# Attention and ternary feed-forward block on eight cores: w3's results stored by row tile, and transfers, buffers and projection units placed anew

**Profiler page.** How to read it: one execution, slowest core, us unless ns; L and a number is a source line. 1 busy time by engine, 2 the same in 40 slices (tenths; PEclk the granted TensorE clock), 3 DMA queues, 4 the chain that set the end, 5 groups by cost and what they waited for, 6 DMA issues and landing times.

```text
span 2948.5 us, 58713 instructions; the slowest of 8 cores (2903.8 to 2948.5 us)
## 1 busy us (share of the span) xinstructions
PE 2788.8 (95%) x20367; PEld 1663.2 (56%) x20516; DVE 1439.9 (49%) x2666; ACT 1291.4 (44%) x2312; POOL 377.3 (13%) x628
## 2 busy tenths in 40 slices
PE   5999999999999979999999889999999699999999
PEld 2544444444444436666666556666666456666665
DVE  3422222222223245666666556666665456666664
ACT  2537888888878722333333113232322123232321
POOL 1210001000010011111111211111111211111112
PEclk9999999999999989999999999999999899999999
DMA  8486575664574998778786997777777988888865
GB/s 176 113 162 91 80 84 79 81 90 76 76 87 69 140 94 143 132 123 134 124 132 126 189 135 132 125 132 125 132 125 168 137 127 134 129 132 127 133 133 107
DMA packets 142347, 356.23 MB, mean 121 GB/s; under 512 B 30960, under 2 KB 65904, under 8 KB 141680
## 3 DMA queue, kind: packets, MB, share of 16 engines
q0 software_dynamic: 89568, 293.64, 65.5%
q1 hardware_dynamic: 52496, 58.84, 9.1%
HBM read 570.53 MB, written 50.33 MB: 211 GB/s over the span
## 4 chain that ended last, share of the span: by engine, by line
PE 83%; DMA 9%; issue 2%; ACT 2%; SPq 1%; DVE 1%; POOL 0%; another core or an unknown queue 0%; DVEq 0%; ACTq 0%; POOLq 0%
PE PS L488 55%; PE PS L389 14%; PE PS L404 4%; PE PS L420 4%; DMA out<-Rc 3%; PE PS L367 2%; PE PS L338 1%; PE PS L348 1%; DMA out<-AC 1%; SPq L979 1%; DMA Wv<-Wv 1%; DMA xin<-xk 1%; DMA W<-w_d 1%; DMA h_d<-HO 1%; ACT eT L556 1%
## 5 line engine op out<-in xcount | busy, mean ns | idle before, releaser
L575 ACT ACTIVATE Rc<-Rc,cv 128x342 f32<-128x342 f32 (+1 forms) x384 | 222.8, 580 | 971.8 <-DVE Rc L761 971.8
L556 ACT ACTIVATE eT<-PS,p 128x512 bf16<-128x512 f32 x972 | 593.2, 695 | 113.7 <-PE PS L404 104.2
L389 PE MATMUL PS<-XN,W 128*128 128x512 bf16 x1927 | 540.7, 382 | 18.9 <-issue 7.3
L488 PE MATMUL PS<-Bh,W 128*128 128x342 bf16 (+1 forms) x2688 | 406.8, 309 | 6.3 <-DMA W<-w_d 3.2
L488 PE MATMUL PS<-Ah,W 128*128 128x342 bf16 (+1 forms) x2496 | 374.8, 308 | 0.5 <-DMA W<-h1sl 0.4
L488 PEld LDWEIGHTS PS<-Bh,W 128*128 128x128 bf16 x2688 | 262.5, 98 | 140.7 <-issue 7.3
L488 PEld LDWEIGHTS PS<-Ah,W 128*128 128x128 bf16 x2496 | 242.8, 97 | 123.4 <-issue 1.2
L488 PE MATMUL PS<-Bt,W 128*128 128x342 bf16 (+1 forms) x1792 | 285.8, 312 | 24.2 <-DVE W L749 24.2
L488 PE MATMUL PS<-Bt,X 128*128 128x342 bf16 (+1 forms) x1792 | 283.7, 310 | 8.9 <-DVE X L747 8.9
L488 PE MATMUL PS<-At,X 128*128 128x342 bf16 (+1 forms) x1664 | 264.7, 311 | 26.6 <-DVE X L747 26.6
L675 DVE SCALAR_TENSOR_TENSOR TH<-TH,PS 128x512 f32<-128x512 f32 x128 | 87.9, 687 | 399.9 <-ACT TH L536 396.0
(11 more groups left out here) (87 smaller groups left out, 2584.9 us busy)
## 6 DMA issues: line engine op xcount, KB each, us to landing
W<-h1sl POOLq DMA_DIRECT2D x192, 512.0 KB, 7.2
W<-h2sl POOLq DMA_DIRECT2D x192, 512.0 KB, 6.9
W<-w POOLq DMA_DIRECT2D x64, 512.0 KB, 8.6
W<-w_d POOLq DMA_DIRECT2D x48, 512.0 KB, 6.2
xin<-xk SPq DMA_DIRECT2D x32, 512.0 KB, 4.7
w_d<-w3sl POOLq DMA_DIRECT2D x8, 1024.0 KB, 18.0
out<-AC POOLq DMA_DIRECT2D x32, 256.0 KB, 5.3
h_d<-HO SPq DMA_DIRECT2D x64, 85.5 KB
```

The source lines that it names most:

```text
L389: t = e.matmul(bank, W12[j % NW12][:, 0 if kind == "w1" else 1, i, :], own(i, tc), start=(i == 0), stop=(i == 7))
L488: m = e.matmul(bank[:, 0:n], W[r][:, c, :], ops[PRODUCTS[r]][:, c, 0:n], start=(c == 0), stop=(c == 15))
L556: e.activation(eT[(n + k) % 8][:, :], BK[RING[M_OF[n + k] % 4]], AF.Exp, bias=p2[:, h * 32 + kt:h * 32 + kt + 1], scale=0.125).then_inc(s_ ...
L575: e.activation(R_[:, 0:n], R_[:, 0:n], AF.Gelu, bias=0.0, scale=cv[:, c0:c0 + 1]).then_inc(s_ac, 1)
```

**Timings so far.**

| what | value |
|---|---|
| median time, 3 runs | 2949.49 us (2941.84 to 3203.83) |
| time of the profiled execution | 2950.02 us, span 2948.5 us |
| spans of the 8 cores | 2903.8 to 2948.5 us |
| TensorE matmul busy | 2788.8 us (95%) |
| VectorE, ScalarE, GpSimd busy | 49%, 44%, 13% |
| granted TensorE clock, slowest core | 0.982 |
| share of the ending chain: PE, DMA | 83%, 9% |
| w3 result store of 171 KB, issue to landing | 16.8 us median, 32 of them |
| gated-value load of 684 KB, issue to landing | 20.0 and 22.4 us median |

**Computes.**

```python
xn = layernorm(x)                                   # x: (4, 4096, 1024) f32
q, k, v = (split_heads(xn @ W + b) for W, b in ...) # 16 heads of 64
scores = q @ k.T / sqrt(64) + slope[h] * (pos_k - pos_k.T)
ctx = softmax(scores) @ v
attn = ctx @ Wo + bo
h = silu(xn @ w1.T * s1) * (xn @ w2.T * s2)         # 1024 -> 4096
h = gelu(h @ h1.T * s_h1)                           # 4096 -> 4096
h = gelu(h @ h2.T * s_h2)                           # 4096 -> 4096
out = x + attn + h @ w3.T * s3                      # 4096 -> 1024
```

**Patch.**

- Each row tile's two w3 results of one half (c11 with c12, c21 with c22) lie side by side in a row of 684 columns. In the first two passes one accumulating transfer of 342 KB stores a row; in the third each result is stored alone, as before. There are two sets of rows, used in turn.
- w3's weight quarters are issued by SyncE, no longer by GpSimd. The gated values of the next pass are issued by ScalarE, h11 and h21 during the last row tile of h2 and the other two at its end; formerly SyncE issued all four at its end.
- The gated values of the third pass lie without gaps (340 columns) in memory and on the core.
- HO has six tiles instead of eight, HO and AC lie elsewhere, and ScalarE waits for their stores ahead of row tile 2 instead of 0. Three quarters of row tile 1 are loaded after the last w2 product, ahead of the last Wo products.
- At the start, the fourth x tile is loaded before the wait for Wv, ScalarE takes a tile's deviation after its copy and units (first six tiles), and the units of heads 0 to 7 are dealt out over tiles 9 to 17, with an XV copy for each V unit.

```diff
 def tile_units(kt):
-    u = v_units(kt, 1) + v_units(kt, 0)
-    return u + k_units(kt // 4, 1) + k_units(kt // 4, 0) if kt % 4 == 0 else u
+    return v_units(kt, 1) + (k_units(kt // 4, 1) if kt % 4 == 0 else [])
...
-for _i in range(6, NKT):
+for _i in range(2, NKT):
     AFTER[_i] = tile_units(33 - _i)
 AFTER[31] = AFTER[31] + tile_units(1) + tile_units(0)
+for _m in range(9):
+    AFTER[9 + _m] = AFTER[9 + _m] + v_units(31 - _m, 0) + {3: k_units(7, 0), 7: k_units(6, 0), 8: k_units(5, 0)}.get(_m, [])
...
-NHO, NW12 = 8, 5
+NHO, NW12 = 6, 5
...
-    h_d = nc.dram_tensor("h_d", [3, 2, 128, 32, 342], BF16, kind="Internal").ap()
+    h_d = [nc.dram_tensor(f"h_d{p}", [2, 128, 32, HN[p]], BF16, kind="Internal").ap() for p in range(3)]
...
+    R = {k: sb("R" + k, [128, 342], F32, DYN_AT + 1376 * i) for i, k in enumerate(("p1", "u2", "u3"))}
+    ROWS = [[sb(f"ROW{i}{hf}", [128, 684], F32, at) for hf, at in enumerate(two)]
+            for i, two in enumerate(((DYN_AT + 4128, DYN_AT + 6880), (DYN_AT + 21920, TAB_AT + 800)))]
...
     def operands(p, y):
 
-        return SETS[(p + y) % 2]
+        return SETS[(p + y) % 2] if p < 2 else PACKED[(p + y) % 2]
...
     def scalar_program(e):
...
         for i in range(NKT):
-            if i + 3 < NKT:
-                deviation(i + 3)
             e.wait_ge(s_tr, i + 1)
...
+            if 6 <= i < NKT - 3:
+                deviation(i + 3)
...
+            if i < 6:
+                deviation(i + 3)
...
-        for q in range(NHO):
-            e.wait_ge(l_ho[q], 16 * HO_END[1][q])
-        for a in range(8):
-            e.wait_ge(l_ac[a], 16 * AC_CNT[24 + a])
...
             e.copy(R["p1"][:, 0:n], BK[7 * J % 8][:, 0:n]).then_inc(s_p1, 1)
+            if next_pass:
+                load_gated_values(p + 1, ("h11", 1, 0, 0))
+            if J == 2:
+                for q in range(NHO):
+                    e.wait_ge(l_ho[q], 16 * HO_END[1][q])
+                for a in range(8):
+                    e.wait_ge(l_ac[a], 16 * AC_CNT[24 + a])
             for r in range(4):
                 result(J, r)
+                if next_pass and r == 0:
+                    load_gated_values(p + 1, ("h21", 3, 1, 0))
+                elif next_pass and r == 3:
+                    e.wait_ge(s_pr, 7 * J + 7)
+                    load_gated_values(p + 1, ("t1", 0, 0, 1))
+                    load_gated_values(p + 1, ("h22", 2, 1, 1))
...
         def result_used(J, r):
...
+            p, y, j = LAYERS[J]
+            hf = RESULTS[r][2]
+            if y == 2 and j:
+                if 2 * p + j // 2:
+                    e.wait_ge(l_o[hf][j % 2], stored(2 * p + j // 2))
...
     def gpsimd_program(e):
...
+            if FILL[f] == ("w2", 127):
+                e.wait_ge(s_fd, f + 1)
+                for k in ("11", "12", "21"):
+                    load_quarter(k, 1)
...
-                e.dma_start(out[j + 4 * hf][:, TOK[p][t]:TOK[p][t] + HN[p]], R[name][:, 0:HN[p]],
-                            accum_op=ALU.add).then_inc(l_o[r], 16)
+                if p == 2:
+                    e.dma_start(out[j + 4 * hf][:, TOK[p][t]:TOK[p][t] + HN[p]], result_tile(J, name)[:, 0:HN[p]],
+                                accum_op=ALU.add).then_inc(l_o[hf][j % 2], 16)
+                elif r > 1:
+                    e.dma_start(out[j + 4 * hf][:, TOK[p][0]:TOK[p][0] + 2 * HN[p]], ROWS[j % 2][hf][:, :],
+                                accum_op=ALU.add).then_inc(l_o[hf][j % 2], 16)
...
     def sync_program(e):
...
-        for i in range(3):
+        for i in range(4):
             load_x(i)
         e.wait_ge(l_wv[1], 16)
-        load_x(3)
         load_x(4)
...
-        for p in range(2):
-            e.wait_ge(s_pr, 7 * JOF[p, 2, 0])
-            load_gated_values(p + 1)
+
+        def load_narrow_quarter(k, J):
+            _, _, j = LAYERS[J]
+            fo = j + (int(k[0]) - 1) * 4
+            e.wait_ge(l_w3[fo], 16)
+            c = 16 * (int(k[1]) - 1)
+            e.dma_start(QW[k][J % 2][:, :, :], w3_d[fo][:, c:c + 16, :]).then_inc(l_n[k][j % 2], 16)
+
+        for J in [JOF[p, 2, j] - 2 for p in range(3) for j in range(4)]:
+            e.wait_ge(s_pr, 7 * J + 1)
+            e.wait_ge(s_sm, 8 * J + 6)
+            load_narrow_quarter("11", J + 2)
...
```

More of the change, by code:

```diff
@@ L79 @@
 NU = len(UNITS)
-V_DONE = {kt: max(n for n, u in enumerate(UNITS) if u[0] == "V" and u[1] == kt) + 1 for kt in range(NKT)}
+VUNITS = [(n, u[1]) for n, u in enumerate(UNITS) if u[0] == "V"]
+NXV = len(VUNITS)
+XV_OF = {n: q for q, (n, kt) in enumerate(VUNITS)}
+OTHER_HALF_DONE = max(n for n, u in enumerate(UNITS) if (u[1] if u[0] == "V" else 4 * u[2]) > 15) + 1
 BATCHES = [[(qc, P, k) for k in range(kt, min(kt + 2, NKT))]
@@ L232, in build_nc @@
     TH = [sb(f"TH{i}", [128, 512], F32, DYN_AT + 14336 + 2048 * i) for i in range(2)]
[L233 to L236, removed]
+    HO = [sb(f"HO{i}", [128, 512], BF16, XIN_AT + 4096 + 1024 * i) for i in range(NHO)]
+    AC = [sb(f"AC{i}", [128, 512], F32, at)
+          for i, at in enumerate((DYN_AT + 22016, DYN_AT + 24064, 36864, 38912, 40960, 47104, 34816, XIN_AT + 2048))]
     W12 = [sb(f"W12{i}", [128, 2, 8, 128], BF16, at)
-           for i, at in enumerate((32768, 36864, 40960, DYN_AT + 8448, XIN_AT + 5120))]
+           for i, at in enumerate((32768, 36864, 40960, DYN_AT + 8448, XIN_AT))]
     Wo = sb("Wo", [128, 8, 1024], BF16, 49152)
@@ L244, in build_nc @@
         {k: sb("A" + k, [128, 16, 342], BF16, A_SZ * i) for i, k in enumerate(OPS)}]
+    PACKED = [{k: t.rearrange("p c n -> p (c n)")[:, 0:16 * HN[2]].rearrange("p (c n) -> p c n", n=HN[2])
+               for k, t in of.items()} for of in SETS]
     QW = {k: [sb(f"W{k}{i}", [128, 16, 128], BF16, at) for i, at in enumerate(two)] for k, two in (
@@ L250, in build_nc @@
     X2 = sb("X2", [128, 16, 128], BF16, X_AT + 4096)
-    R = {k: sb("R" + k, [128, 342], F32, DYN_AT + 1376 * i)
-         for i, k in enumerate(("p1", "u2", "u3", "c11", "c12", "c21", "c22"))}
-    TF = [sb(f"TF{i}", [128, 342], F32, TAB_AT + 800 + 1376 * i) for i in range(2)]
+    R = {k: sb("R" + k, [128, 342], F32, DYN_AT + 1376 * i) for i, k in enumerate(("p1", "u2", "u3"))}
+    ROWS = [[sb(f"ROW{i}{hf}", [128, 684], F32, at) for hf, at in enumerate(two)]
+            for i, two in enumerate(((DYN_AT + 4128, DYN_AT + 6880), (DYN_AT + 21920, TAB_AT + 800)))]
+    R2 = {}
+    for i, of in enumerate((R, R2)):
+        for hf in range(2):
+            for t in range(2):
+                of[f"c{hf + 1}{t + 1}"] = ROWS[i][hf][:, 342 * t:342 * t + 342]
+    TF = [ROWS[1][1][:, 342 * t:342 * t + 342] for t in range(2)]
     PS2 = [nc.alloc_psum_tensor(f"PS{i}", [128, 1024], F32).ap() for i in range(4)]
@@ L272, in build_nc @@
     l_w3 = [sem(f"l_w3{i}") for i in range(8)]
+    l_n = {k: [sem(f"l_n{k}{i}") for i in range(2)] for k in QW}
     l_q = {k: [sem(f"l_q{k}{i}") for i in range(2)] for k in QW}
-    l_o = [sem(f"l_o{i}") for i in range(4)]
+    l_o = [[sem(f"l_o{hf}_{i}") for i in range(2)] for hf in range(2)]
     s_idf, s_sel, s_idb = sem("s_idf"), sem("s_sel"), sem("s_idb")
@@ L312, in operands, with stored, result_tile @@
     def operands(p, y):
-        return SETS[(p + y) % 2]
-    def arrived(e, k, J):
-        e.wait_ge(l_q[k][J % 2], 16 * (J // 2 + 1))
+        return SETS[(p + y) % 2] if p < 2 else PACKED[(p + y) % 2]
+    def stored(n):
+        return 16 * (n + max(0, n - 4))
+    def result_tile(J, name):
+        _, y, j = LAYERS[J]
+        return R2[name] if y == 2 and j % 2 == 1 and name in R2 else R[name]
+    def arrived(e, k, J):
+        p, y, j = LAYERS[J]
+        if y == 2:
+            e.wait_ge(l_n[k][j % 2], 16 * (2 * p + j // 2 + 1))
+        else:
+            e.wait_ge(l_q[k][J % 2], 16 * (HCNT[J] // 2 + 1))
     def tensor_program(e):
@@ L335, in tensor_program @@
                     e.wait_ge(l_wv[pa // 4], 16)
-                    e.wait_ge(s_xv, 32 - kt)
+                    q = XV_OF[n]
+                    e.wait_ge(s_xv, q + 1)
                     for d in range(8):
-                        t = e.matmul(bank[:, 0:(pb - pa) * 128], XV[kt % 4][:, d, :], Wv[:, d, pa * 128:pb * 128],
+                        t = e.matmul(bank[:, 0:(pb - pa) * 128], XV[q % 4][:, d, :], Wv[:, d, pa * 128:pb * 128],
                                      start=(d == 0), stop=(d == 7))
@@ L570, in result @@
             name, of, hf, t = RESULTS[r]
-            n, R_ = HN[p], R[RESULTS[r][0]]
+            n, R_ = HN[p], result_tile(J, name)
             e.wait_ge(s_cm, 7 * J + of + 1)
@@ L578, in result, with load_gated_values @@
                 e.activation(R_[:, 0:n], R_[:, 0:n], AF.Identity, bias=0.0, scale=cv[:, c0:c0 + 1]).then_inc(s_ac, 1)
-        for q in range(NHO):
-            e.wait_ge(l_ho[q], 16 * HO_END[1][q])
-        for a in range(8):
-            e.wait_ge(l_ac[a], 16 * AC_CNT[24 + a])
+        def load_gated_values(p, what):
+            k, q, hf, t = what
+            for half in range(2):
```

(89 more changed lines are left out.)

**After the run.** Faster: a run takes 3.3% less time than it did.

The changed kernel takes 0.9671 of the time before, with a 95% interval of 0.9625 to 0.9717; on 2949.5 us that is about 2852 us, or 97 us less. The profiled execution took 2854.45 us. (The ratios leave out launches in which the cores of one die ran at a lower clock, so the plain medians beside them are not compared.)

A forecast was written before the change was run, and what follows sets the result against it. TensorE, busy for 95% of the span, was taken as the bound, so only its idle time and slower matmuls could be won: 52 + 15 + 8 = 75 us, and 2949.5 - 75 = 2874 us, range 2846 to 2908 us.

The forecast's parts named there:

- The main cause: Layers: TensorE waits 64.0 us for VectorE's two weight sums, in eleven stalls; two alternating sets of w3 row tiles shorten VectorE's waits.
- three transfers: Old chain: last HO store at the layers' start, w3 result stores at both pass ends, gated-value load before the third pass.
- the named wait: Layers' start: ScalarE waits for the HO stores before its first copy; dropping this should remove the 14.9 us stall.
- the stall of 14.9 us: Layers' start: expected to go once ScalarE no longer waits for the HO stores before its first copy.
- The sum for the layers: Dense layers: 52 us of TensorE's waits for weight sums plus 15 us of clock lost after stalls.
- the predicted 52: Dense layers: 52 of the 64 us TensorE waits for weight sums go; a remainder stays as transfer engines are nearly full.
- the 15 us foreseen: Clock after stalls in the layers: ten stalls gone, about 1.5 us each as an estimate, 15 us more.
- a stall of 12.4 us: Very start: TensorE waits for ScalarE's copy; loading a tile earlier frees it, counted as 8 us because weights and tiles compete.
- The feared way to a slower kernel: Six HO tiles stall filler products, w3 quarters and gated values crowd pass ends: about 2965 us; slower by over 2%: 0.03.

**Why the prediction was right, and where its steps were wrong.**

The prediction was 2874 us with a range of 2846 to 2908 us; the time came out near 2852 us. Direction, size and range held, in part because errors cancelled. On the mean core the layers gave 53 us where 67 were predicted, the very start 14.6 us where 8 were, and the attention stage 15.7 us where the sum had nothing; the slowest core, which is the metric, won 12 us on top.

**The main cause held.** The prediction said that at the ends of the passes VectorE is late with the weight sums because it waits for the stores of w3's results, and that two alternating sets of result tiles end this. The pass ends gave 41.3 us of the 83.8 us that the mean core (the mean over the eight cores) won, the largest share. With the 342 KB transfer kept but one set of result tiles, so that each result again waits for the store of the row tile before, the mean core took 38.4 us longer over the two pass ends and the kernel went back to 0.9855 of the old time, from 0.9671. VectorE then stood still up to 11.7 us at a time for a store, 30.1 us in all at the first pass end, against 2.6 us with two sets, and TensorE's next product came late. So the main cause of the measured gain is the second set of result tiles. In that run the store was a 342 KB one, which starts only when both of its results are done; one set with each result stored alone, as in the old kernel, was not run, so how much of the old loss is this wait alone is not known exactly.

**The other three parts at the pass ends are small once that wait is gone.** Storing each result alone cost 4.4 and 5.0 us; late gated values with gaps cost 1.4 and 6.3 us; w3's weight quarters issued by GpSimd cost nothing (-0.1 and 0.0 us). With the 38.4 us they add up to more than the 41.3 us of the whole; that the wait for the store covers them when it is there is my reading, and no run shows it.

**The old chain was read too briefly.** The prediction named three transfers in it: the HO store, the result stores and the gated values. At the first pass end the old chain also holds 27.4 us of a w3 quarter's load and 15.8 us of an h1 quarter's:

```profile
1646.69 27.38 DMA W<-w_d
1720.28 15.83 DMA W<-h1sl
```

Changing the issuer of the w3 quarters alone did nothing, as said. Ahead of the gated values of the third pass stand 34 us in which SyncE did nothing but issue their loads, whose rows of 680 bytes lay 684 bytes apart. That issuing took 43 to 46 us on cores 1, 2, 5 and 6 and 26 to 31 us on the other four, and on the same four cores the second pass end was longer, 202 against 189 us on average. The agreement is no proof; the slow issuing by SyncE was never put back alone.

**The layers' start: the named wait was one of two.** The prediction expected the stall of 14.9 us to vanish when ScalarE no longer waits for the HO stores before its first copy. It is 7.5 us now, on the slowest core of each kernel, and the stage is 10.5 us shorter on the mean core. Putting that wait back cost 9.0 us, but nearly as much was lost by something the prediction had not counted: the change also copies w3 to memory earlier in the attention stage, and putting these copies back to their old times, the last one just ahead of the layers, cost 8.7 us with the wait still gone. Then the weight quarters of row tile 1 arrive late (a stall of 16.0 us). Without either part alone nearly the whole gain is lost, so each is needed and their costs cannot be added. A third part was not put back alone: in the old kernel GpSimd too waited for the HO stores and asked for row tile 1's weight quarters only at 1101.0 us, where it now asks for three of them at 1030.3 us. The remaining stall of 7.5 us waits for the fourth, asked for at 1044.5 us behind eight stores of AC.

**The sum for the layers, 52 + 15 = 67 us, was near on the slowest core (61 us), but its terms were off.** On the slowest cores of the two profiles TensorE's idle time in the layers fell from 70.9 to 20.9 us, 50 us for the predicted 52: the waits for weight sums went almost entirely (64.0 to 0.9 us), while the waits for weight quarters rose from 6.7 to 20.0 us. The clock gave back less than the 15 us foreseen: matmul groups just behind stalls were about 19 us slower than at full clock before and about 9 us after, 9 to 10 us gained. The stalls fell from 16 to 5, so each one gone gave back some 0.9 us of clock (an estimate from these numbers), not the 1.5 us foreseen, and four of the five left, of 3.1 to 7.5 us, each still have a granted clock of 0.50 in or right behind them.

**The very start was undersized.** The prediction took 8 us of a stall of 12.4 us, for fear that weights and row tiles would compete. The mean core won 14.6 us before its first query product, and the old order put back cost 14.1 us. On the slowest cores the named stall was about rightly sized: 12.4 us became 0.3 us, but a new wait of 5.2 us for a normalised tile, whose load lands late, came behind it, so some 7 us were won there. What the prediction left out is the wait for the second half of Wv (6.9 us), which is gone too; the other heads' units now come later, when their weights have landed.

**The attention stage was missed, and its cause is open.** The prediction's sum has no term for it, yet the mean core won 15.7 us there. It is neither the staging of w3 (-0.6 us with the old times) nor the order of the early units (-0.5 us with the old order) nor the wait ahead of the layers. The kernel with late gated values and one scratch tensor with gaps was 11.0 us longer here. Its late loads come after this stage, but this stage stores the gated values to that scratch tensor, so the tensor's layout is the first suspect. In the old trace TensorE's idle time in this stage is in short stalls of 4.2 us at most. Three kernels that change nothing before the layers moved the stage by 3.8, -2.1 and -4.8 us, so some 5 us of any such number can be scatter between runs. What was not tried: the new places and number of the HO tiles, and the scratch tensor by itself.

**The slowest core won more than the mean.** The metric is the slowest of eight. Its gain was 95.5 us where the mean core's was 83.8 us. Most of the difference lies at the second pass end: there the old kernel's slowest core, one of the four with the long issuing, took 203.3 us and the mean core 195.6 us, where the changed kernel's cores take 172 to 176 us. The prediction's sum was read on that one core and never compared with the others.

**The feared way to a slower kernel did not come.** Six HO tiles instead of eight, and two engines issuing loads at the pass ends, brought no long stall: no computing engine waits for an HO store in the trace any more, and VectorE's waits at the first pass end hold one of 2.6 us for a result store.

**What to carry to other kernels.**

When an engine on the path writes into a tile that a slow accumulating transfer is still reading, ask how many tiles of work lie between the two: one more set of tiles was worth 38 us here, while making the transfers wider was worth 9, with a wide spread between cores, and choosing the issuer of the weight quarters beside them nothing. Read a stall as possibly held by two waits: at the start of the layers each of two parts, put back alone, cost nearly the whole gain. Keep bulk copies that have slack away from the point where the next stage asks for its first weights. And look at how long an engine takes to issue a load, not only at how long the load takes.

**What the runs showed of the hardware that was not expected.**

- Issuing a load is not free when its pieces are short. Eight loads of 680 KB in pieces of 680 bytes held ScalarE for 18.9 us and stalled TensorE for 13.7 us behind it. In the same kernel eight loads of 684 KB without gaps took ScalarE 6.8 us, and in the changed kernel the 680 KB ones without gaps took 5.0 us. SyncE, in the old kernel, needed 45.7 us for the loads with gaps and 5.8 us for those without.
- Landing times of the result stores did not follow their size. At the pass ends the medians by core were 10.7 to 15.6 us for 342 KB in the changed kernel, 11.6 to 20.2 us for 171 KB with each result stored alone, and only 7.9 to 9.3 us for 342 KB with one set of result tiles. In the third pass, where no gated values follow, stores of 170 KB landed in 6.5 us (changed kernel) and 4.2 us (each result stored alone) on the slowest cores.
- The issuing queue of the weight quarters, GpSimd's or SyncE's, made no difference that can be seen (-0.1 and 0.0 us at the pass ends).
